# Token transposes moved behind the projection, their evictions behind the decays, in a Mamba scan with a BitNet FFN

**Profiler page.** The page is one execution under the profiler, slowest core; times in us unless marked ns, Lnnn a source line. Parts: engine busy times, 40 slices in busy tenths (PEclk is TensorE's granted clock), DMA queues, the critical chain, the costliest instruction groups (busy, mean ns, idle before and its releaser), DMA issues.

```text
span 3723.7 us, 58539 instructions; the slowest of 8 cores (3703.6 to 3723.7 us)
## 1 busy us (share of the span) xinstructions
PE 3470.1 (93%) x17412; PEld 2311.1 (62%) x17412; DVE 2771.0 (74%) x3001; ACT 2195.0 (59%) x4174; POOL 1962.8 (53%) x1605
## 2 busy tenths in 40 slices
PE   7999998999989879888779999999999999999998
PEld 6887887888878778777754444444444444444443
DVE  4989989999999999999988777777777433334342
ACT  4988878878788888888876577777761000000000
POOL 4988989989899898999961222222210000000000
PEclk8888788887987999999989999999999999999999
DMA  6868556565655666656678787888879665665651
GB/s 205 243 197 234 181 195 179 179 195 188 198 178 168 202 192 198 191 176 209 203 276 276 240 258 256 261 274 286 285 233 280 170 142 147 166 162 136 162 156 51
DMA packets 339226, 756.49 MB, mean 203 GB/s; under 512 B 187616, under 2 KB 196448, under 8 KB 293600
## 3 DMA queue, kind: packets, MB, share of 16 engines
q1 hardware_dynamic: 314448, 645.52, 57.4%
q0 software_dynamic: 24080, 106.97, 9.5%
q10 hardware_dynamic: 384, 0.26, 0.0%
HBM read 577.28 MB, written 118.75 MB: 187 GB/s over the span
## 4 chain that ended last, share of the span: by engine, by line
PE 60%; DVE 17%; issue 9%; ACT 9%; DMA 3%; POOL 2%; DVEq 0%; ACTq 0%; SPq 0%; POOLq 0%
PE pb L1651 24%; PE pb L1625 21%; PE pb L1531 8%; DVE pb L1150 8%; DVE hcb L1170 5%; ACT pb L771 5%; PE pb L1546 4%; PE pb L1513 2%; POOL ub L1384 2%; DMA wsl<-w2t 1%; DVE hcb L1150 1%; DVE bnst L1079 1%; ACT wsl L698 1%; PE pb L1506 1%; DMA bbf<-bc_s 1%
## 5 line engine op out<-in xcount | busy, mean ns | idle before, releaser
L1384 POOL TENSOR_TENSOR ub<-dxt,bbf 128x1024 f32<-128x1024 f32 x512 | 1206.8, 2389 | 65.5 <-DMA bbf<-bc_s 56.6
L1531 PE MATMUL pb<-xlt,wxt 128*128 128x256 f32 x4096 | 1020.1, 409 | 22.7 <-DVE dtb L1132 21.8
L1531 PEld LDWEIGHTS pb<-xlt,wxt 128*128 128x128 f32 x4096 | 828.9, 206 | 156.0 <-issue 33.9
L771 ACT ACTIVATE pb<-dtb,appT 128x255 f32<-128x255 f32 x2048 | 852.9, 463 | 115.3 <-DVE pb L1150 73.9
L1625 PE MATMUL pb<-w1s,xq1t 128*128 128x512 fp8e4 x4096 | 884.7, 379 | 2.2 <-ACT w1s L1000 2.2
L1651 PE MATMUL pb<-w2s,xq2t 128*128 128x512 fp8e4 x4096 | 884.2, 379 | 0.0
L1150 DVE TENSOR_TENSOR_SCAN pb<-pb,ub 128x1024 f32<-128x1024 f32 x355 | 813.8, 2292 | 54.1 <-ACT pb L771 16.4
L1546 PE MATMUL pb<-identT,hcb 128*128 128x128 f32 x4064 | 592.5, 311 | 179.5 <-DVE hcb L1170 178.8
L1625 PEld LDWEIGHTS pb<-w1s,xq1t 128*128 128x128 bf16 x4096 | 400.8, 98 | 485.0 <-issue 2.7
L1651 PEld LDWEIGHTS pb<-w2s,xq2t 128*128 128x128 bf16 x4096 | 400.8, 98 | 483.3
L1546 PEld LDWEIGHTS pb<-identT,hcb 128*128 128x128 f32 x4064 | 554.4, 162 | 217.4 <-issue 211.2
(11 more groups left out here) (109 smaller groups left out, 2659.9 us busy)
## 6 DMA issues: line engine op xcount, KB each, us to landing
wxt<-wxpt SPq DMA_DIRECT2D x128, 1024.0 KB, 7.1
wsl<-w1t SPq DMA_DIRECT2D x72, 1024.0 KB, 7.5
wsl<-w2t SPq DMA_DIRECT2D x64, 1024.0 KB, 7.6
gp<-w2t SPq DMA_DIRECT2D x128, 512.0 KB, 5.4
g_s<-gb SPq DMA_DIRECT2D x256, 256.0 KB, 4.1
gp<-g_s SPq DMA_DIRECT2D x128, 512.0 KB, 5.1
w1r<-w1t POOLq DMA_DIRECT2D x112, 512.0 KB, 5.9
tok<-x SPq DMA_DIRECT2D x32, 1024.0 KB, 8.7
```

Source lines behind the costliest of these rows:

```text
L771: e.activation(out=a_ps[g % 2][:, n * TC + 1:(n + 1) * TC], in_=dtb[k % 3][:, 1:TC], func=AF.Exp, scale=app[:, dh * NST + s:dh * NST + s + ...
L1384: e.tensor_mul(ub[:, at_:at_ + 4 * TC].rearrange("p (n t) -> p n t", n=4), dxt[k % 2].unsqueeze(1).to_broadcast([128, 4, TC]), bbf[:, j * ...
L1531: mm = e.matmul(x_ps, wxt[k % 2][:, dc * 128:(dc + 1) * 128], xlt[c % 2][:, dc * TC:(dc + 1) * TC], start=(dc == 0), stop=(dc == ND - 1))
```

**Old kernel.**

- time of the profiled execution: 3725.19 us
- its span in the profile: 3723.7 us
- spans of the eight cores: 3703.6 to 3723.7 us
- granted TensorE clock, mean of a core: 0.929 to 0.947
- TensorE matmul busy: 3470.1 us (93%)
- VectorE busy: 2771.0 us (74%)
- ScalarE busy: 2195.0 us (59%)
- GpSimd busy: 1962.8 us (53%)

**Reference program.**

```python
# layer 0, first half: selective scan on the normalised tokens
x_proj = jnp.einsum('bld,ed->ble', x, W_xproj)        # 2048 -> 2048 + 16 + 16
dt = jax.nn.softplus(x_proj[..., :Dm])
B_ssm, C_ssm = x_proj[..., Dm:Dm + N], x_proj[..., Dm + N:]
A = -jnp.exp(A_log)
...
A_bar = jnp.exp(dt_t[..., None] * A)
h = A_bar * h + dt_t[..., None] * B_t[:, None, :] * x_t[..., None]
y_t = jnp.einsum('bdn,bn->bd', h, C_t) + D * x_t
...
x = x + _layernorm(scan(_layernorm(x)))
# second half: h = bitlinear(x, w1, b1); gelu; bitlinear(h, w2, b2)
# bitlinear: layer norm, activations rounded to 8 bits by row maximum,
# weights rounded to -1, 0, 1 by the mean of their absolute values
x = x + _layernorm(ffn(_layernorm(x)))
```

**Change tried.** A step's whole projection now stands ahead of its slots. Slot 0 waits for the last eviction of the step's y; slot 1 follows slot 0 with nothing of the projection between them. ScalarE evicts both slots at the end of its step, behind the decays of the next step and the carried states, where only "bc" was evicted before. The first transpose group moves from slot 1 to slot 0 of step 8, and the others up with it, so that both "bc" have a step of their own (10 and 13). In the FFN the 16 late weight slices go to the tiles 7, 9, ..., 37 in place of 6, 8, ..., 36.

```diff
@@ the slots
-            misc_at(k0 + 8, 1, ("x", c + 1, 0))
-            misc_at(k0 + 9, 0, ("x", c + 1, 1))
-            misc_at(k0 + 9, 1, ("x", c + 1, 2))
-            misc_at(k0 + 10, 0, ("x", c + 1, 3))
-            misc_at(k0 + 10, 1, ("bc", c + 1, 0))
-            misc_at(k0 + 11, 0, ("x", c + 1, 4))
-            misc_at(k0 + 11, 1, ("x", c + 1, 5))
-            misc_at(k0 + 12, 0, ("x", c + 1, 6))
-            misc_at(k0 + 12, 1, ("x", c + 1, 7))
+            for dh, slot, key in ((8, 0, 0), (8, 1, 1), (9, 0, 2), (9, 1, 3), (11, 0, 4), (11, 1, 5),
+                                  (12, 0, 6), (12, 1, 7)):
+                misc_at(k0 + dh, slot, ("x", c + 1, key))
+            misc_at(k0 + 10, 0, ("bc", c + 1, 0))
             misc_at(k0 + 13, 0, ("bc", c + 1, 1))
...
-    slice_of = {6 + 2 * i: first_of[NK] + i for i in range(16)}
+    slice_of = {7 + 2 * i: first_of[NK] + i for i in range(16)}
@@ act_ssm
-            if (k, 0) in at_step and at_step[k, 0][0] != "bc":
-                act_evict(e, at_step[k, 0])
             if k + 1 < NK:
                 for n in range(4):
                     act_decay(e, k + 1, 0, n)
-            if (k, 1) in at_step and at_step[k, 1][0] != "bc":
-                act_evict(e, at_step[k, 1])
...
             for slot in range(2):
-                if (k, slot) in at_step and at_step[k, slot][0] == "bc":
+                if (k, slot) in at_step:
                     act_evict(e, at_step[k, slot])
-                    if slot == 0:
-                        act_bc_store(e, c + 1)
+            if dh == 13 and c + 1 < NCH:
+                act_bc_store(e, c + 1)
@@ pe_ssm
             if k + 3 < NK:
-                pe_xproj(e, k + 3, 0, 6)
-            if (k, 0) in at_step:
-                if k >= 1:
-                    e.wait_ge(s_ye, k)
-                pe_misc(e, at_step[k, 0])
-                last = misc[at_step[k, 0]] + 1
-            if k + 3 < NK:
-                pe_xproj(e, k + 3, 6, 11)
-            if (k, 1) in at_step:
-                pe_misc(e, at_step[k, 1])
-                last = misc[at_step[k, 1]] + 1
-            if k + 3 < NK:
-                pe_xproj(e, k + 3, 11, ND)
+                pe_xproj(e, k + 3, 0, ND)
+            for slot in range(2):
+                if (k, slot) in at_step:
+                    if slot == 0:
+                        e.wait_ge(s_ye, k)
+                    pe_misc(e, at_step[k, slot])
+                    last = misc[at_step[k, slot]] + 1
```

**Effect.** Run time went up by 1.4%.

| | before | after |
|---|---|---|
| all timed runs, us | 3696.58, 3697.67, 3835.83, 4019.95 | 3745.86, 3746.15, 3752.28, 3752.74 |
| median of these runs | 3766.75 us | 3749.22 us |
| runs that the ratio compares | 3696.58, 3697.67 | all four |
| profiled execution: time / span | 3725.19 / 3723.7 us | 3746.15 / 3744.6 us |
| granted TensorE clock, mean of a core | 0.929 to 0.947 | 0.965 to 0.969 |

The kernel became slower: the ratio of the times is 1.0141, 95% interval 1.0117 to 1.0165, about 52 us. The two medians point the other way only because two of the four runs of before (3835.83 and 4019.95 us) fell into a slower state of the chip; the ratio leaves them out.

What follows compares the result with a forecast made beforehand. It took TensorE's own sequence in steps 8 to 13 as the bound: about 6.3 us a chunk, 44 us in seven, +37 to +44 us on 3725 us; it predicted 3760 us, between 3705 and 3850 us.

Steps and rivals of the forecast that it cites:

- hidden evictions come into the open on TensorE: Steps 8 to 13 of seven chunks: ScalarE's evictions, 0.60 us each, lose the projection matmuls that hid them; 6.3 us a chunk.
- the late weight slices change nothing: FFN: moving the late slices costs nothing, since TensorE waits only 2.2 us in the whole first product.
- putting the decays ahead of the evictions gives little: Steps 8 to 13: the new order on ScalarE gives VectorE little, as VectorE isn't what ends last there; no size given.
- its own sum: Whole kernel: +37 to +44 us on 3725 us, about 1.1% slower.
- A step with two groups: Steps with two transpose groups: 0.85 us for each eviction with its hand-overs, 1.7 us a step.
- Step 9: Step 9 of a chunk: pays the two-group cost of 1.7 us in full.
- Step 8: Step 8 of a chunk: pays perhaps 1 us, because its chain still lies on VectorE.
- Steps 11 and 12: Steps 11 and 12 of a chunk: each pays the two-group cost of 1.7 us in full.
- the one stretch that the prediction read: Profile before, 1147.9 to 1239.5 us: the chain of waits stays on TensorE with nothing between, leaving only for B's load.
- A step 13 with its eviction in the open: Step 13 of a chunk: about 0.5 us for an eviction that it mostly showed already.
- the gift at the chunk's end: Step 13's projection, done 4.32 us sooner, may give back some 1 us a chunk at its end.
- The stated rival: ScalarE held at evictions, softplus and decays late, VectorE's loop grows 3 us a step: about 3810 us; slower-by-over-2% chance 22%.

**Why the prediction was right and where it was wrong.**

**The main cause.** The kernel became 1.4% slower because TensorE and ScalarE now pass one PSUM bank to and fro and TensorE has nothing to do meanwhile. In the kernel before, a group of transposes was followed by more projection matmuls, and ScalarE evicted it under them. After the change both groups of a step stand at the end of TensorE's step, the second waits for the first one's eviction, and the next state sums for the second one's. The trace after shows 101.7 us of such waits in TensorE (52.4, 35.7 and 13.6 us). In the mean of all cores TensorE is as busy in steps 8 to 15 of a chunk as with both engines' orders put back (100.6 and 100.8 us) but idle for 17.5 instead of 10.2 us: 14.1 us of waits for evictions are new, and 6.8 us of other waits are gone. About half of the new waits, 7.2 us a chunk or 50 us in seven chunks, thus lengthened the steps, nearly all of it in the steps with two groups. With both engines' orders put back and the new slots kept, the kernel took 3706.22 us beside 3701.82 to 3712.48 us of the kernel before.

**Right: the mechanism and its place.** The prediction said that hidden evictions come into the open on TensorE in steps 8 to 12, that the end pays for them, that the late weight slices change nothing, and that putting the decays ahead of the evictions gives little. The FFN took 894.3 us from first to second product against 894.9 us. With ScalarE's new order alone, TensorE's put back, the kernel took 2.5% more than before, so the decays put first brought no gain there.

**Wrong: the base, the step that failed.** The prediction added its loss to the time of the profiled execution, 3725.19 us, and said 3760 us; the addition gives 3762 to 3769 us. Beside the median of 3835.83 us that was given for the kernel before, this reads as a gain, while its own sum said 37 to 44 us slower; the kernel became 52 us slower. The runs put the base elsewhere: the profiled execution was granted 0.79 and 0.83 of the clock in early stretches of the scan stage, and two runs of before took 3696.58 us, which stood among the three times given, and 3697.67 us. That base with the same sum gives some 3740 us; with the measured loss of 52 us it gives the 3749.22 us that was measured. So it is luck that 3760 came within 11 us: a base 28 us too high made up for a loss taken 8 to 15 us too small. The text should have said that the median wasn't its base.

**Wrong: the sizes of the sum, in both directions.** A step with two groups was taken at 0.85 us for each eviction, 1.7 us in all. The two waits measured 0.94 and 1.26 us in step 11: the sum had too little for the time from the end of the eviction to the next matmul of TensorE, 0.24 us ahead of transposes and 0.56 us ahead of the state sums. Step 9 grew by 2.3 us, all of its waits. Step 8 was taken at 1 us and grew by 2.2 us: there ScalarE came late because it stood 1.9 us in the mean at the carried states, which VectorE had not finished and which now come ahead of the eviction, and TensorE waited 4.1 us in the mean for slot 0's eviction. So an engine that evicts at the end of its step hands on the lateness of whatever it waits for there. Steps 11 and 12 grew by only 1.2 and 1.5 us, less than their waits: that nothing stands between TensorE's matmuls held for the one stretch that the prediction read, but in the mean of all cores and chunks TensorE was idle for 7.4 us in steps 8 to 15 of that profile, and for 10.2 us at the higher clock with the orders of before, and it had slack to give. A step 13 with its eviction in the open grew by 0.3 us, where 0.5 us were taken. The sum was 6.3 us a chunk against 7.2 measured.

**Wrong: the gift at the chunk's end.** The earlier projection of step 13 was to give back 1 us a chunk. GpSimd's waits for B did fall, from 56.6 to 25.2 us, but step 0 of a chunk took 17.07 us against 17.03 us with both orders put back, so nothing reached the end.

**The stated rival**, ScalarE held at the evictions so that the loop grows by 3 us a step, did not come about in the changed kernel: softplus waited for TensorE 20.0 us in the whole stage, against 66.6 us before. A form of it is real one edit away: with five tiles of the projection put behind the slots softplus waited 128.2 us, and the ratio was 1.0285.

**What to carry to other kernels.**

When two engines share a buffer in turns, count the turns that have no other work behind them: each costs the waiting engine the eviction and both hand-overs, here 0.9 to 1.3 us, not 0.6, and more where the other engine is itself kept waiting ahead of its turn, here 4.1 us in step 8. The order of the producer and that of the consumer are one choice: here TensorE's half of the new order alone gave 1.020 and ScalarE's alone 1.025, both together 1.014 and neither 1.00 (the intervals of 1.020 and 1.014 overlap; steps 8 to 15 took 119.8 and 118.0 us), so a single reverted half tells little about which half costs. Take the base of a forecast from the lowest times, not from the profiled execution, and look at the granted clock of that profile before reading an engine as bound.

**What the runs showed of the hardware.**

The same kernel can be granted quite different clocks in executions whose times differ little: the kernel before took 3725.19 us with its cores at 0.929 to 0.947 over the span, and 3702.84 us in a later execution with its cores at 0.940 to 0.972. The clock records of the first hold a third value beside 1.0 and 0.5: the slowest core stood at 0.8125 for 921 of its 3724 us. No core of the profile after was ever at that value, with nearly the same work, and there the FFN stage ran on all eight cores at 1.00. In the Trainium skill, page "TensorE: Matmul & The Clock Gate", the section "Seeing it yourself" tells of a limiter that can hold a whole die at 13/16 of 2.4 GHz. 13/16 is the 0.8125 of the records, and no run here shows what set it off.

ScalarE began an eviction 0.10 us after TensorE's last transpose by the trace, where the ends of matmuls are modelled, and TensorE began transposes 0.24 us and state sums 0.56 us after an eviction ended. What makes the one before the state sums twice as long stays open. It didn't depend on how long TensorE had waited before: from the end of slot 1's matmuls to the state sums it was 1.27 or 1.28 us in all four pairs of a chunk, in the mean of all cores and chunks.
